# Gather and output stages of a graph network: eight groups in flight instead of four, a ring of four pairs, and loads moved to other stages

## What was changed

1. Second edge pass: eight groups in flight (eight PSUM banks, rows and one-hots in memory of the first pass that is free by now). Rows are weighed three groups ahead of the add instead of one.
2. The fourth of the four one-hots of a group is made by DVE in one comparison (`pick`); ACT makes three.
3. PE waits once for two groups; it no longer waits for `added`, since DVE's own order covers it.
4. The weights of the output stage and of the feed-forward stage are loaded at the start of the second edge pass, on SyncE's queue ahead of the v rows.
5. Output stage: the ring of inputs and normalized inputs is four pairs long instead of two.
6. The experts' weights are loaded by GpSimd's queue instead of ACT's, at the same place in the program.
7. Buffers of the setup and maximum stages lie in memory of other stages, and some semaphores are merged.

```diff
 def gather_phase(nc, g, a):
-    RING = 4
+    RING = 8
+    LEAD = 3
...
+        BY_ACT = UNIT - 1
...
         def _(sp):
+            sp.dma_start(g.wo[:], a.Wo.rearrange("(c p) n -> p c n", p=P)).then_inc(dense_in, 16)
+            sp.dma_start(g.bo[:, 0, :], bcast(a.bo, [P, D])).then_inc(dense_in, 16)
+            sp.dma_start(g.alpha[:], bcast(a.alpha, [P, 1])).then_inc(dense_in, 16)
+            w1, w2, b1, b2, beta, gain, bias = g.ffn_weights
+            sp.dma_start(w1[:], a.W1.rearrange("(c p) n -> p c n", p=P)).then_inc(dense_in, 16)
+            sp.dma_start(w2[:], a.W2.rearrange("(c p) n -> p c n", p=P)).then_inc(dense_in, 16)
...
             with sp.Fori(0, LAPS) as i:
...
                     act.wait_ge(placed, j + 1)
-                    for s in range(UNIT):
+                    for s in range(BY_ACT):
                         nc.scalar.activation(far[:, r % 2, s, :], g.iota_row[:], ACT.Abs, bias=place[:, r, s:s + 1],
                                              scale=-1.0).then_inc(far_ready, 1)
...
-                    nc.scalar.activation(onehot[:, r, :, :], far[:, r % 2, :, :], ACT.Relu,
+                    nc.scalar.activation(onehot[:, r, 0:BY_ACT, :], far[:, r % 2, :, :], ACT.Relu,
                                          bias=one_p[:], scale=-1.0).then_inc(selected, 1)
...
+            def pick(j, r):
+                dve.wait_ge(placed, j + 1)
+                dve.wait_ge(summed, j + 1)
+                nc.vector.tensor_scalar(onehot[:, r % RING, BY_ACT, :], g.iota_row[:], place[:, r % RING, BY_ACT:UNIT], None,
+                                        ALU.is_equal)
...
                 for r in range(RING):
                     j = i * RING + r
-                    if not (last_lap and r == RING - 1):
-                        weigh(i, j + 1, r + 1)
-                    add(j, r, wins[r])
+                    if not (last_lap and r + LEAD >= RING):
+                        pick(j + LEAD, r + LEAD)
+                        weigh(i, j + LEAD, r + LEAD)
+                    add(j, r, wins[r % 4])
...
-                for r in range(RING):
-                    j = i * RING + r
-                    pe.wait_ge(selected, j + 1)
-                    pe.wait_ge(weighted, j + 1)
-
-                    pe.wait_ge(added, j + 1)
-                    for s in range(UNIT):
+                for pair in range(RING // 2):
+                    pe.wait_ge(selected, i * RING + 2 * pair + 2)
+                    pe.wait_ge(weighted, i * RING + 2 * pair + 2 + RING)
+                    for r in (2 * pair, 2 * pair + 1):
+                        for s in range(UNIT):
...
 def attention_out_phase(nc, g, a):
+    AHEAD = 4
...
-        xs = t.sb("xs_o", [P, 2, 2, D])
-        h0 = t.sb("h0", [P, 2, 2, D])
+        xs = t.sb("xs_o", [P, AHEAD, 2, D])
+        h0 = t.sb("h0", [P, AHEAD, 2, D])
...
-            sp.dma_start(wo[:], a.Wo.rearrange("(c p) n -> p c n", p=P)).then_inc(w_in, 16)
...
-            sp.sem_inc(h0_ready, 2)
+            sp.sem_inc(h0_ready, AHEAD)
...
-            dve.sem_inc(x1_ready, 2)
-            dve.wait_ge(w_in, 48)
+            dve.sem_inc(x1_ready, AHEAD)
...
-                pe.wait_ge(x1_ready, n + 1)
+                pe.wait_ge(x1_ready, n - 1 + AHEAD)
...
 def ffn_phase(nc, g, a):
...
+        @block.gpsimd
+        def _(pool):
+            nc.gpsimd.dma_start(g.w1[:].rearrange("p e (c n) -> p (e c) n", c=KC),
+                         a.E1.rearrange("e (c p) n -> p (e c) n", p=P)).then_inc(weights_in, 16)
...
-            act.dma_start(g.w1[:].rearrange("p e (c n) -> p (e c) n", c=KC),
-                         a.E1.rearrange("e (c p) n -> p (e c) n", p=P)).then_inc(weights_in, 16)
...
             act.sem_inc(h_act, HR)
```

More of the change, by code:

```diff
@@ L85, in setup_phase @@
         win_i = t.sb("win_i", [P, SCOLS], i32)
-        ends_g = t.sb("ends_g", [P, SCOLS, 2 * P], i32)
+        SPAN = SCOLS * P
+        ends_g = g.r1[:, 0:2 * SPAN].bitcast(i32).rearrange("p (c e) -> p c e", c=SCOLS)
+        ew_g, rel_g, srcf_g, key_g, ok_g = (g.r1[:, (2 + n) * SPAN:(3 + n) * SPAN].rearrange("p (c e) -> p c e", c=SCOLS)
+                                            for n in range(5))
         dst_g, src_g = ends_g[:, :, 0:P], ends_g[:, :, P:2 * P]
[L88 to L92, removed]
         relb_g = t.sb("relb_g", [P, SCOLS, P], bf16)
@@ L126, in _ @@
                 for n, column in enumerate((of_group_i, base_i, of_group.bitcast(i32))):
-                    sp.dma_start(a.groups_d[n:n + 1, :].rearrange("o (c p) -> p (o c)", p=P), column[:]).then_inc(groups_out, 16)
-            sp.dma_start(a.v_d.rearrange("(n p) d -> p n d", p=P)[:, STEPS:STEPS + 2, :], no_rows[:]).then_inc(groups_out, 16)
-            sp.wait_ge(groups_out, 64)
+                    sp.dma_start(a.groups_d[n:n + 1, :].rearrange("o (c p) -> p (o c)", p=P), column[:]).then_inc(rows_out, 16)
+            sp.dma_start(a.v_d.rearrange("(n p) d -> p n d", p=P)[:, STEPS:STEPS + 2, :], no_rows[:]).then_inc(rows_out, 16)
+            sp.wait_ge(rows_out, 96)
             sp.dma_start(g.group_row[:], a.groups_d[0:1, :]).then_inc(rows_in, 16)
@@ L133, in _ @@
             sp.wait_ge(laid, 1)
-            sp.dma_start(a.rel_d.rearrange("o (c p e) -> p (o c) e", p=P, e=P), relb_g[:]).then_inc(keys_out, 16)
-            sp.wait_ge(keys_out, 16)
+            sp.dma_start(a.rel_d.rearrange("o (c p e) -> p (o c) e", p=P, e=P), relb_g[:]).then_inc(rows_out, 16)
+            sp.wait_ge(rows_out, 112)
             sp.wait_ge(rows_in, 80)
@@ L226, in _ @@
                 link(nc.vector.tensor_scalar(rel_g[:, c, :], dst_g[:, c, :], win_base[:, c:c + 1], None, ALU.add))
[L227 to L231, removed]
+            link(nc.vector.tensor_scalar(ok_g, rel_g, 0.0, None, ALU.is_ge))
+            link(nc.vector.scalar_tensor_tensor(ok_g, rel_g, float(P), ok_g, ALU.is_lt, ALU.mult))
+            link(nc.vector.scalar_tensor_tensor(key_g, dst_g, 1.0, ok_g, ALU.add, ALU.mult))
+            link(nc.vector.tensor_copy(relb_g[:], rel_g))
+            nc.vector.tensor_copy(srcf_g, src_g).then_inc(laid, 1)
             for c in range(SCOLS):
@@ L757, in softmax_phase @@
         block = ctx.enter_context(nc.Block())
-        sT_flat = sT[:, :, :].rearrange("p j e -> p (j e)")
+        sT_flat = sT.rearrange("p j e -> p (j e)")
         gap = g.gap
@@ L883, in gather_phase @@
         t = Tools(nc, ctx)
-        v = t.sb("v_rows", [P, RING, UNIT, ACC])
+        edge_rows = g.edge_rows[:, 0:RING * UNIT * (ACC + P)]
+        v = edge_rows[:, 0:RING * UNIT * ACC].rearrange("p (r s c) -> p r s c", r=RING, s=UNIT)
         place = t.sb("place_v", [P, RING, UNIT])
-        far = t.sb("far_v", [P, 2, UNIT, P], bf16)
+        BY_ACT = UNIT - 1
+        far = t.sb("far_v", [P, 2, BY_ACT, P], bf16)
         one_p = t.sb("one_pv", [P, 1])
-        onehot = t.sb("onehot_v", [P, RING, UNIT, P])
+        onehot = edge_rows[:, RING * UNIT * ACC:].rearrange("p (r s e) -> p r s e", r=RING, s=UNIT)
         sum_ps = [t.ps(f"sum_ps{r}", [P, 512]) for r in range(RING)]
@@ L894, in gather_phase @@
         summed, added = t.sem("ag_summed"), t.sem("ag_added")
+        dense_in = t.sem("ag_dense_in")
         block = ctx.enter_context(nc.Block())
@@ L902, in _ @@
         def _(sp):
+            sp.dma_start(g.wo[:], a.Wo.rearrange("(c p) n -> p c n", p=P)).then_inc(dense_in, 16)
[4 more added lines that the diff above has]
+            sp.dma_start(w2[:], a.W2.rearrange("(c p) n -> p c n", p=P)).then_inc(dense_in, 16)
+            with nc.allow_non_contiguous_dma(reason="short vectors"):
+                for into, vector in ((b1, a.b1), (gain, a.ln2_g), (bias, a.ln2_b)):
+                    sp.dma_start(into[:], vector.rearrange("o (c p) -> p (o c)", p=P)).then_inc(dense_in, 16)
+            sp.dma_start(b2[:], bcast(a.b2, [P, D])).then_inc(dense_in, 16)
+            sp.dma_start(beta[:], bcast(a.beta, [P, 1])).then_inc(dense_in, 16)
+            sp.dma_start(g.wg[:], a.Wg.rearrange("(c p) n -> p c n", p=P)).then_inc(dense_in, 16)
             with sp.Fori(0, LAPS) as i:
@@ L909, in _ @@
                     sp.dma_start(v[:, r, :, 0:D], v_steps[:, bass.ds(base, UNIT), :]).then_inc(v_in[r], 16)
+            sp.wait_ge(dense_in, 16 * 11)
         @block.scalar
@@ L929, in _ @@
             nc.gpsimd.memset(one_p[:], 1.0).then_inc(cleared, 1)
-            pool.sem_inc(far_ready, RING * UNIT)
+            pool.sem_inc(far_ready, RING * BY_ACT)
+            pool.sem_inc(weighted, RING)
             with pool.Fori(0, LAPS) as i:
@@ L934, in _ @@
                     base = base_of(mybir.EngineType.Pool, j)
-                    pool.wait_ge(far_ready, (j + 1) * UNIT)
+                    pool.wait_ge(far_ready, (j + 1) * BY_ACT)
+                    pool.wait_ge(weighted, j + 1)
                     nc.gpsimd.tensor_tensor(place[:, r, :], g.rel[:, bass.ds(base, UNIT)],
@@ L960, in lap @@
             def lap(i, last_lap):
```

(93 more changed lines are left out.)

20 lines of the change are left out of this document (9 added, 11 removed).

## The program it belongs to

```python
ex = jnp.exp(scores - m[dst])                       # edges x 8 heads
s = jax.ops.segment_sum(ex, dst, num_segments=n)
attn = ex / s[dst]
out = jax.ops.segment_sum(attn[:, :, None] * v[src], dst, num_segments=n)
out = out.reshape(n, D) @ Wo + bo
x = x + alpha * out
xn = _layernorm(x, ln2_g, ln2_b)
ff = jax.nn.gelu(xn @ W1 + b1, approximate=False) @ W2 + b2
x = x + beta * ff
```

## Where the time went without the edit

| | |
|---|---|
| median of 3 runs | 2923.29 us (2923.01 to 2926.3) |
| the profiled execution's own time | 2923.02 us |
| its span | 2921.2 us |
| mean granted TensorE clock | 0.879 |
| PE / DVE / ACT / POOL busy | 81% / 60% / 42% / 47% |
| bytes from and to HBM | 425.17 MB read, 150.71 MB written |

### One profiled run, no edit

How to read it: one execution, slowest core, us unless ns; L and a number is a source line. 1 busy time by engine, 2 the same in 40 slices (tenths; PEclk the granted TensorE clock), 3 DMA queues, 4 the chain that set the end, 5 groups by cost and what they waited for, 6 DMA issues and landing times. The chain is left out here.

```text
span 2921.2 us, 47211 instructions
## 1 busy us (share of the span) xinstructions
PE 2361.6 (81%) x9899; PEld 1821.6 (62%) x9900; DVE 1764.3 (60%) x2720; ACT 1216.3 (42%) x2623; POOL 1369.2 (47%) x1630
## 2 busy tenths in 40 slices
PE   1998777777787777733999999875999995899998
PEld 0655455555555555522676777654888884788887
DVE  6656777677777777777777777662444448222222
ACT  0213322232332323323999999742445440333332
POOL 2007777777777777730444444330000000577776
PEclk9998877777877777765999999997999996999999
DMA  6229999999999999931888888734111110344443
GB/s 139 93 96 323 342 339 338 337 342 338 341 339 346 337 343 341 339 104 59 251 252 251 255 251 252 224 101 153 54 47 52 52 49 7 58 72 72 72 71 59
DMA packets 457743, 576.32 MB, mean 197 GB/s; under 512 B 51667, under 2 KB 391205, under 8 KB 457591
## 3 DMA queue, kind: packets, MB, share of 16 engines
q0 software_dynamic: 88624, 248.91, 28.4%
q1 hardware_dynamic: 248568, 208.62, 23.4%
q10 hardware_dynamic: 120526, 118.52, 11.7%
HBM read 425.17 MB, written 150.71 MB: 197 GB/s over the span
## 5 line engine op out<-in xcount | busy, mean ns | idle before, releaser
L559 POOL DMA_INDIRECT x_or_keys<-kv_table,k_stage x832 | 787.9, 947 | 258.3 <-issue 230.2
L710 PE MATMUL q_ps<-r,onehotT 128*128 x1664 | 579.6, 509 | 97.8 <-ACT onehotT L639 96.2
L988 PE MATMUL sum_ps<-v_rows,onehot_v 128*128 128x264 f32 x1984 | 474.1, 392 | 59.7 <-ACT onehot_v L924 53.4
L710 PEld LDWEIGHTS q_ps<-r,onehotT 128*128 128x128 f32 x1664 | 405.0, 255 | 185.1 <-issue 115.4
L988 PEld LDWEIGHTS sum_ps<-v_rows,onehot_v 128*128 128x128 f32 x1984 | 362.9, 190 | 170.9 <-ACT onehot_v L924 100.5
L578 DVE TENSOR_TENSOR x_or_keys<-x_or_keys,ep_ps 128x1024 f32<-128x1024 f32 x208 | 253.2, 1217 | 233.8 <-DMA x_or_keys<-kv_table,k_stage 226.8
L645 ACT COPY k_stage<-src 128x4 int32 x204 | 39.4, 193 | 706.9 <-DVE x_or_keys L578 701.0
L919 ACT ACTIVATE far_v<-iota_row,place_v 128x128 bf16<-128x128 f32 x992 | 314.1, 387 | 43.2 <-POOL place_v L937 28.4
L950 DVE TENSOR_TENSOR v_rows<-v_rows 128x1024 f32<-128x1024 f32 x248 | 303.1, 1223 | 37.3 <-DMA v_rows<-v_by_step 19.7
L585 DVE TENSOR_TENSOR x_or_keys<-x_or_keys,q_ps 128x1024 f32<-128x1024 f32 x208 | 252.5, 1214 | 57.9 <-PE q_ps L710 57.2
L694 PE MATMUL ep_ps<-we,ef 128*128 128x64 f32 x832 | 163.1, 328 | 139.8 <-DVE x_or_keys L578 132.1
(11 more groups left out here) (270 smaller groups left out, 3058.9 us busy)
## 6 DMA issues: line engine op xcount, KB each, us to landing
v_rows<-v_by_step SPq DMA_DIRECT2D x248, 512.0 KB, 4.4
v_by_step<-x_or_keys ACTq DMA_DIRECT2D x208, 512.0 KB
ef<-in_ef_t SPq DMA_DIRECT2D x832, 32.0 KB
x_or_keys<-kv_table,k_stage POOLq DMA_INDIRECT x832
kv_table<-x_or_keys SPq DMA_DIRECT2D x50, 256.0 KB, 2.0
expert_w<-in_E ACTq DMA_DIRECT2D x2, 4096.0 KB, 21.1
x_or_keys<-in_x SPq DMA_DIRECT2D x1, 6400.0 KB, 27.2
xs_o<-in_x SPq DMA_DIRECT2D x25, 256.0 KB, 2.7
```

What stands on the lines that cost most here:

```text
L559: nc.gpsimd.indirect_dma_start(out=k[:, p, s, :], out_offset=None, in_=a.kv_d, in_offset=bass.IndirectOffsetOnAxis(ap=stage[:, p, s:s + 1] ...
L710: last = nc.tensor.matmul(q_ps[p % 2][:, s * D:(s + 1) * D], onehotT[:, p % 2, s, :], g.q[:, bass.ds(win, 1), :].rearrange("p o d -> p (o ...
L988: last = nc.tensor.matmul(sum_ps[r][:, 0:ACC], onehot[:, r, s, :], v[:, r, s, :], start=(s == 0), stop=(s == UNIT - 1))
```

## Measured

Change in run time: -3.4%.

The changed kernel takes 2824.48 us (median of 4 runs, 2821.26 to 2824.93) against 2924.25 us before in the same comparison: ratio 0.9656, 95% interval 0.9639 to 0.9673.

A forecast was written before the change was run, and what follows sets the result against it. The prediction took ACT and PE to share the second edge pass's bound, with PE binding at 1.89 us a group after the change. It summed 2923 - 42 + 5 - 8 - 25 = 2853 us, range 2826 to 2880.

The forecast's parts named there:

- 248 x 0.17 = 42 us: Second edge pass: a group falls from about 2.06 us to PE's busy time of 1.89 us, 42 us less.
- With eight groups in flight the two no longer wait for each other: Second edge pass: ACT and PE stop waiting for each other's single group, so one group takes 1.89 us.
- DVE goes to 1.79 us: Second edge pass: a 128-column comparison, estimated at 0.22 us, raises DVE from 1.57 to 1.79 us for a group.
- The case named for the other side: Second edge pass: slowed GpSimd, or DVE, binds at 2.25 us a group, 47 us more; about 2942 us, slower 0.03.
- 5 us more for the loads ahead of the v rows: Start of the second edge pass: moved loads cost 5 us more, DVE's clearing of the sums hiding most.
- 8 us less in the output stage, nothing from the ring of four: Output stage: moved loads leave its starting path, 8 us less; the ring of four gives almost nothing.
- 25 us less at the start of the feed-forward stage: Feed-forward start: experts' loads on GpSimd's queue free ACT, for which PE waited 25.8 us; 25 us less.

## Afterwards

### Why the prediction had the direction right and the saving too small

**The main cause.** The prediction was 2853 us; the kernel took 2824.5 us. In the second edge pass a group went from 2.07 to 1.77 us, and 72.6 of the 98 us between the profiled spans lie between PE's first matmul there and the last add. 1.77 us is PE's own pace: eight matmul instructions that start 0.2217 us apart (451 in 100 us). When only three of four matmuls were left in each group, everything else kept, the kernel took 2794.9 us, 30 us less, so that PE was the bound. In the kernel before, PE waited for ACT's one-hots, and ACT for the places that POOL computes: with nothing to hold it ACT begins the one-hots of a group 1.92 us after those of the last (1601.86 and 1603.78 us), and its waits for POOL, 23.5 us in 400, add 0.12 us for a group, by estimate 2.04 of the 2.07 us. The kernel reached PE's pace because three changes came together: ACT makes one one-hot less, eight groups are in flight, and DVE weighs the rows three groups ahead of the add (a lead of three; with the eight groups in flight it is called the depth below):

- with eight in flight, the lead of three and all four one-hots by ACT it took 2852.7 us, 1.91 us for a group, with ACT busy 98.3% and no longer waiting for POOL;
- with DVE's one-hot but four groups in flight and a lead of one, the kernel took 2912.1 us, and the pass was 22 us longer than before the change (554.7 against 533.1 us). DVE's third instruction had come into the circle of PE's end, add, comparison, weighing, PE, and PE waited for the weighing;
- with DVE's one-hot and eight in flight but a lead of one it took 2901.0 us, 2.11 us for a group: the longer ring alone mends little;
- with DVE's one-hot, four in flight and a lead of two it took 2873.4 us, 2.02 us for a group, and DVE waited for v rows 53.5 us in 400;
- with all of it except PE's wait in pairs it took 2821.4 us: the pairs give nothing. Between this kernel and the one with eight in flight and a lead of one the lead alone differs, and it is worth 80 us.

DVE's one-hot without the depth goes with a pass 22 us longer, the depth without the one-hot with one 38 us shorter, and both together with one 68 us shorter (533.1 to 464.6): each is worth more with the other. The first two figures hold some 2 and 4 us by which PE's first matmul came later in those kernels, and all of them have the moved loads and no wait of PE for the add. How much of the 38 us is the longer ring and how much the longer lead stays open, as does a ring of four with a lead of three.

**The step that failed: PE's pace, taken from its busy time.** The prediction took PE's busy time before the change, 91.73 us in 100 us or 1.89 us for a group, for the least that PE needs, and counted 248 x 0.17 = 42 us. The true floor is 1.77 us, and the term measured 72.6 us. The row of one matmul explains it. The line of the matmul in the kernel before, 1600 to 1610 us (durations in ns: least, median, most):

```profile
L988 PE MATMUL sum_ps<-v_rows,onehot_v x41: 386/386/461, 1599.6 to 1609.7; 128*128 128x264 f32 x41
```

A matmul lasts 386 ns from start to end, but the next can start 222 ns behind it. Inside a burst the overlap hides this, while each burst ends with a tail of 386 - 222 = 164 ns that counts as busy although the next group could have used it. Before the change PE's work came in bursts, most of them of two groups. The timeline of the kernel before has (start, duration, idle before and its releaser)

```profile
1884.50 3.80 PE L988 MATMUL sum_ps<-v_rows,onehot_v 128*128 128x264 f32 x16 [0.34 <-ACT onehot_v L924]
1888.52 2.02 PE L988 MATMUL sum_ps<-v_rows,onehot_v 128*128 128x264 f32 x8 [0.22 <-issue]
```

Sixteen matmuls take 3.55 us in a stream and eight 1.77 us, so each burst shows 0.25 us too much: the tail, and some 0.08 us for one start that comes late (the row's longest matmul, 461 ns). Shared by two groups that is 0.12 us, which is the difference between the 1.89 us of the busy time and the 1.77 us of the pace. Busy time over groups is thus an upper bound of what a group needs. The same misreading made PE share the bound with ACT in the prediction: of PE's waits between 1400 and 1800 us, 32.2 us, 29.1 us ended with ACT's one-hots, so ACT held PE, and PE was not at its floor. The same error went into what was expected of the kernel with three of four matmuls: DVE's busy time in the changed kernel gave 1.71 us for a group, and its measured pace, when it was the bound, is 1.67 us.

The Trainium skill warns of this reading for TensorE, in "Perfetto Trace Analysis", section "Identifying the Most-Contended Engine": matmul busy time does not tell how close TensorE is to its roof, because matmuls are pipelined, and the matmul work done against the peak and the busy time of the weight loads are to be looked at instead. The trace agrees: before the change matmuls were busy 91.73 us in 100 but weight loads only 70.08, and at PE's full pace, after it, 100.00 and 85.46. By the weight loads PE stood at 82% of its pace before, near the 86% that the times of a group give (1.77 / 2.07); by its busy time it stood at 92%. For DVE the same section of the Trainium skill calls busy time a fair measure; here it was 2% off (1.71 against 1.67 us). The Trainium skill, "TensorE: Matmul & The Clock Gate", section "Step-by-step: what each phase is for", has the mechanism, the drain of one matmul beneath the fill of the next; the 386 ns of duration beside 222 ns from start to start fit it, though the ends of matmuls are modelled in the profile.

**"With eight groups in flight the two no longer wait for each other": right in outcome, incomplete in cause.** PE is indeed busy 100.00 us in 100. But the ring's length, which the prediction named, is only a part of it; the lead of three, which it did not weigh, is what took the weighing out of the circle (2.11 us for a group with eight in flight and a lead of one, 1.77 with a lead of three).

**"DVE goes to 1.79 us": high, and harmless.** The comparison of 128 columns costs 0.20 us from its start to the next instruction's, near the estimate of 0.22, but the base of 1.57 us for the two other instructions was again busy time. DVE's pace is 1.67 us, and DVE is 0.1 us under PE. The case named for the other side, GpSimd or DVE as the bound at 2.25 us for a group, did not come with the full depth; with four in flight and a lead of one DVE's third instruction did come onto the path, at 2.14 us for a group.

**"5 us more for the loads ahead of the v rows": the size near, in part by luck.** PE's first matmul came 20.62 us after the pass's start, 4.2 us later than before. But with PE waiting for each group by itself, the loads in the same place, it came after 18.03 us, only 1.6 us later than before. So 2.6 of the 4.2 us go with PE's new wait for two weighed groups, for which the prediction had no term. The loads were on the queue first (one of them alone 6.46 us), and DVE's clearing of the sums, 11.28 us, hid the larger part of them; behind it DVE waited 2.79 us for the first v rows.

**"8 us less in the output stage, nothing from the ring of four": right.** The stage is 7.7 us shorter. DVE's wait of 7.22 us for `alpha` is 0.64 us, and two pairs take 6.37 us in both kernels (38.22 us for twelve pairs in the changed one). The circle from add over statistics, divide, turn, ACT's copy and normalization and POOL's bias back to the add is in program order, and a longer ring leaves it. That the ring alone is worth nothing, and what the moved loads are worth, was read from the two traces and not run by itself.

**"25 us less at the start of the feed-forward stage": right.** The first layer's first matmul came 24.7 us earlier within its stage; PE's wait fell from 25.82 us (for ACT's queue, busy issuing the experts' loads) to 1.09 us. This too is read from the traces, not run by itself. POOL issued the same four loads in 5.3 us, and nothing waited for it.

The sum with the one term put right is 2923 - 73 + 5 - 8 - 25 = 2822 us, against 2824.5 us measured; the 2.1 us by which the pass began later in the changed kernel's trace are within the spread of 1354 to 1360 us over the changed kernel and its six variants, which all have the same first part. That the sum comes out so close owes something to the 5 us, of which the loads, as far as the kernel with single waits tells, made 1.6.

### What to carry to other kernels

Take an engine's pace from start to start inside a burst, or from the count of instructions where it ran without a gap, and not from busy time over groups: where the work comes in short bursts, each burst's tail counts as busy. Before giving an idle engine a further instruction, look whether it stands in program order between a result and the next input of the bound engine: there it can cost time although the engine is idle for a quarter of it, until a longer lead takes it off the path. A longer ring, a longer lead and a lighter engine can each be worth little or less than nothing alone; look for the next bound behind each before pricing it.

### What the runs showed of the hardware

The experts' four loads took ACT's queue 27.7 us to issue before the change (0.48, 5.87, 14.84 and 6.49 us); POOL issued the same four in 5.3 us. POOL's four-column subtraction, which computes the places, lasts 0.20 us at the start of the pass, also while DVE clears the sums, but 0.80 to 1.41 us (these two kernels) where it meets DVE's weighing: it then ends together with it. In the kernel before:

```profile
1604.97 1.22 DVE L950 TENSOR_TENSOR v_rows<-v_rows 128x1024 f32<-128x1024 f32 x1
...
1605.25 1.00 POOL L937 TENSOR_TENSOR place_v<-rel,first_key 128x4 f32 x1 [0.39 <-ACT far_v L919]
...
1606.28 1.28 ACT L919 ACTIVATE far_v<-iota_row,place_v 128x128 bf16<-128x128 f32 x4 [0.48 <-POOL place_v L937]
```

The weighing ends at 1606.19 us, the subtraction at 1606.25, and ACT, which waited for it, begins at 1606.28. All subtractions over 0.6 us, 126 in the kernel before and 122 in the changed one, end 0.05 to 0.06 us after a weighing. In the kernel before, DVE's weighing thus reached PE by way of POOL and ACT. In the changed kernel ACT still waited for POOL, 40.3 us between 1400 and 1800 us, but PE had no wait for ACT. The mean was 612 ns before the change and 698 ns after it; it was 985 ns with three of four matmuls, DVE busy all the time, and 863 ns with all one-hots by ACT, DVE busy 82%, where ACT nevertheless had no wait for POOL between 1400 and 1800 us. The mean follows how the two engines' instructions fall together and not DVE's busy share; POOL kept up at 72.39 us busy in 100.
